# Three rows of a first sweep: transposing a normalised 512x128 row off TensorE, by 32x32 squares and a bounce through HBM

**Trace summary.** One profiled execution on the slowest core, in us unless ns is written; L12 is line 12 of the kernel. 1 busy time (PEld: TensorE's weight loads), 2 busy tenths in 40 slices (PEclk: granted clock), 3 DMA queues, 4 the chain that ended last, 5 costly groups with the idle time before them and its releaser, 6 DMA issues.

```text
span 959.6 us, 12918 instructions
## 1 busy us (share of the span) xinstructions
PE 946.9 (99%) x4164; PEld 755.5 (79%) x4164; DVE 694.7 (72%) x856; ACT 500.0 (52%) x620; POOL 32.6 (3%) x43
## 2 busy tenths in 40 slices
PE   7999999999999999999999999999999999999998
PEld 3466778888887788888888888888888888888887
DVE  5999989998986665555476665556765556588996
ACT  1266666666555454444454444345454444567874
POOL 0111011010110000000000000000000000000000
PEclk9999999999999999999999999999999999999999
DMA  8998989897674586676658666575676676669993
GB/s 339 407 370 317 349 302 350 300 311 268 218 239 152 215 282 227 208 252 223 198 179 305 236 232 227 188 240 187 229 261 232 227 238 222 208 217 314 412 395 116
DMA packets 83887, 249.30 MB, mean 260 GB/s; under 512 B 9200, under 2 KB 23024, under 8 KB 83824
## 3 DMA queue, kind: packets, MB, share of 16 engines
q1 hardware_dynamic: 76032, 232.10, 69.1%
q0 software_dynamic: 3520, 14.16, 4.2%
q10 hardware_dynamic: 4272, 2.23, 0.8%
HBM read 241.63 MB, written 6.82 MB: 259 GB/s over the span
## 4 chain that ended last, share of the span: by engine, by line
PE 96%; DMA 2%; ACT 1%; DVE 1%; SPq 0%; issue 0%; ACTq 0%; DVEq 0%
PE p_cur L937 18%; PE p_cur L939 17%; PE p_cur L938 17%; PE p_next L937 11%; PE p_next L939 11%; PE p_next L938 11%; PE p_cur L922 5%; DMA raw<-a_pieces 2%; PE p_first L1020 1%; PE p_rows L975 1%; PE p_turn L1009 1%; PE p_cur L960 1%; PE p_cur L959 1%; PE p_cur L961 1%; PE p_deg L986 1%; ACT a_hi L465 0%
## 5 line engine op out<-in xcount | busy, mean ns | idle before, releaser
L635 DVE TENSOR_TENSOR a_lo<-raw,a_hi 128x1024 fp32r<-128x1024 f32 x377 | 458.6, 1235 | 215.7 <-ACT a_hi L465 210.3
L465 ACT ACTIVATE a_hi<-raw 128x1024 fp32r<-128x1024 f32 x377 | 388.6, 1054 | 304.7 <-PE p_next L939 287.0
L937 PE MATMUL p_cur<-a_hi,v_hi 128*128 128x512 f32 x740 | 294.8, 398 | 0.4 <-issue 0.2
L939 PE MATMUL p_cur<-a_hi,v_lo 128*128 128x512 f32 x740 | 288.7, 390 | 0.0
L938 PE MATMUL p_cur<-a_lo,v_hi 128*128 128x512 f32 x740 | 288.3, 390 | 0.0
L937 PE MATMUL p_next<-a_hi,v_hi 128*128 128x512 f32 x448 | 177.8, 397 | 0.4 <-DVE v_lo L738 0.4
L939 PE MATMUL p_next<-a_hi,v_lo 128*128 128x512 f32 x448 | 174.6, 390 | 0.0
L938 PE MATMUL p_next<-a_lo,v_hi 128*128 128x512 f32 x448 | 174.4, 389 | 0.0
L937 PEld LDWEIGHTS p_cur<-a_hi,v_hi 128*128 128x128 f32 x740 | 139.0, 188 | 32.4 <-issue 4.0
L938 PEld LDWEIGHTS p_cur<-a_lo,v_hi 128*128 128x128 f32 x740 | 139.0, 188 | 30.9 <-issue 2.6
L939 PEld LDWEIGHTS p_cur<-a_hi,v_lo 128*128 128x128 f32 x740 | 138.9, 188 | 29.4
(11 more groups left out here) (127 smaller groups left out, 401.8 us busy)
## 6 DMA issues: line engine op xcount, KB each, us to landing
raw<-a_pieces SPq DMA_DIRECT2D x415, 512.0 KB, 4.7
nodes<-a_nodes POOLq DMA_DIRECT2D x12, 512.0 KB, 6.0
nodes<-a_nodes POOLq DMA_DIRECT2D x8, 640.0 KB, 7.6
bounce<-nat SPq DMA_DIRECT2D x18, 256.0 KB, 2.0
nat<-bounce SPq DMA_DIRECT2D x72, 64.0 KB, 2.0
vt<-x_t SPq DMA_DIRECT2D x8, 256.0 KB, 6.5
yt<-x_nat SPq DMA_DIRECT2D x7, 256.0 KB, 10.5
out<-nat ACTq DMA_DIRECT2D x7, 256.0 KB, 8.0
```

What stands on the lines that cost most here:

```text
L465: nc.scalar.activation(a_hi[:, slot(i), :], raw[:, i % RAW_SLOTS, :], ACT.Copy).then_inc(hi_ready, 1)
L635: nc.vector.tensor_tensor(a_lo[:, slot(i), :], raw[:, i % RAW_SLOTS, :], a_hi[:, slot(i), :].bitcast(F32), ALU.subtract).then_inc(lo_ready, 1)
L937: nc.tensor.matmul(bank[:], vh, hi, start=starts and t == 0, stop=False)
L939: ins = nc.tensor.matmul(bank[:], vl, hi, start=False, stop=ends and t == PT - 1)
```

**Old kernel.**

| | before |
|---|---|
| median of 3 runs | 961.07 us |
| profiled execution, and its span | 961.84 us, 959.6 us |
| PE busy | 946.9 us (99%) |
| DVE busy | 694.7 us (72%) |
| ACT busy | 500.0 us (52%) |
| chain that ended last | PE 96%, DMA 2%, ACT 1%, DVE 1% |
| 32x32-square transposes of 128x512 on DVE, later sweeps | 18, median 711 ns |
| `bounce<-nat`, issue to landing | 256.0 KB, 2.0 us |
| `nat<-bounce`, issue to landing | 64.0 KB each, 2.0 us |
| PE idle between 150 and 320 us, by its waits | 0.7 + 0.4 + 0.4 us |

**Computes.**

```python
A1  = a * A;  A1[diag] += 1 - a                      # a = alpha[0]
inv = 1 / A1.sum(axis=1)                              # 0 where the sum is 0
x   = layernorm(x + relu((inv[:, None] * A1 @ x) @ W.T + b))

t = [x, A @ x]                                        # Chebyshev terms, K = 5
for k in range(2, 5): t.append(2 * (A @ t[-1]) - t[-2])
out = layernorm(x + sum(coeff[k] * t[k] @ theta[k] for k in range(5)))
```

**Modification.** For the rows with g from 4 to 6 (the fifth to the seventh) of the first sweep, TensorE no longer transposes `nat` into `p_turn`. VectorE transposes the 32x32 squares of `nat` into `x_squares`, SyncE's queue writes that tile to HBM and reads it back with the squares in their places into `x_tiles`, and ScalarE copies it into `yt`, where it copied `p_turn` before. The two new tiles lie in the last 512 columns of the second halves of `v_hi` and `v_lo`, which only the eighth row fills. For these rows the normalisation stands at position 10 in place of 11, the squares at 11, the copy into `yt` at 21 (TensorE's turn stood at 15), and `first` at 23 in place of 19. The store is issued after the loads up to the 19th piece past the row's end, the fetches two pieces later. The order of the kernel's later sweeps, which already turn rows in this way, is left as it was.

```diff
@@ -103,6 +103,11 @@
     return NB <= g < (SWEEPS - 1) * NB and 1 <= g % NB <= NB - 2
 
 
+def x_by_queue(g):
+
+    return 4 <= g <= 6
+
+
 def plan_order(pieces, steps):
 
 
@@ -140,7 +145,8 @@
         if kind == "cur" and h == steps[pc["g"]]["last"]:
             g = pc["g"]
             if pc["s"] == 0:
-                stages = CLOSING_FIRST if g == 0 else CLOSING_LAST if g == NB - 1 else CLOSING[0]
+                stages = CLOSING_FIRST if g == 0 else CLOSING_LAST if g == NB - 1 else CLOSING_QUEUE if x_by_queue(g) \
+                    else CLOSING[0]
             elif g == len(steps) - 1:
                 stages = [(0, "tail")]
             elif by_queue(g):
@@ -168,11 +174,12 @@
 ]
 
 
+CLOSING_QUEUE = [(0, "deg"), (4, "w"), (6, "dev"), (7, "rstd"), (10, "norm"), (11, "squares"), (21, "x_land"), (23, "first")]
 CLOSING_FIRST = [(0, "deg"), (4, "w"), (6, "dev"), (7, "rstd"), (9, "norm"), (12, "turn"), (14, "first")]
 CLOSING_LAST = [(0, "deg"), (1, "w"), (1, "dev"), (1, "rstd"), (1, "norm"), (4, "turn"), (5, "first")]
 
 
-def graph_layers(nc, a_pieces, a_nodes, x_nat, x_t, alpha, w_t, b, theta, out, bounce):
+def graph_layers(nc, a_pieces, a_nodes, x_nat, x_t, alpha, w_t, b, theta, out, bounce, x_bounce):
     pieces, steps = plan_pieces()
     order = plan_order(pieces, steps)
     made_by = {(st["s"] + 1, st["n"]): st["g"] for st in steps}
@@ -207,7 +214,10 @@
     queue_rows = [g for g in range(len(steps)) if by_queue(g)]
     queue_at = {g: k for k, g in enumerate(queue_rows)}
 
-    turned_due = {g: sum(1 for q in range(g + 1) if q not in queue_at) for g in range(len(steps))}
+    turned_due = {g: sum(1 for q in range(g + 1) if q not in queue_at and not (q < NB and x_by_queue(q)))
+                  for g in range(len(steps))}
+    x_queue_rows = [g for g in range(NB) if x_by_queue(g)]
+    x_queue_at = {g: k for k, g in enumerate(x_queue_rows)}
     tail = range(len(pieces) - TAIL, len(pieces))
 
 
@@ -234,8 +244,13 @@
         raw = sb("raw", [P, RAW_SLOTS, PW])
         a_hi = sb("a_hi", [P, SPLIT_SLOTS, PW], F32R)
         a_lo = sb("a_lo", [P, SPLIT_SLOTS, PW], F32R)
+        v_hi_at = (nc.sbuf_base + 31) // 32 * 32
         v_hi = sb("v_hi", [P, 2, N], F32R)
+        v_lo_at = (nc.sbuf_base + 31) // 32 * 32
         v_lo = sb("v_lo", [P, 2, N], F32R)
+
+        x_squares = nc.alloc_sbuf_tensor_at("x_squares", [P, BLK], F32, offset=v_hi_at + 4 * (2 * N - BLK))
+        x_tiles = nc.alloc_sbuf_tensor_at("x_tiles", [P, BLK], F32, offset=v_lo_at + 4 * (2 * N - BLK))
         vt = sb("vt", [P, 2, N])
         yt = sb("yt", [P, N])
         th = sb("th", [P, K, P])
@@ -300,6 +315,7 @@
         first_done = sem("first_done")
         stored = [sem(f"stored{q}") for q in range(2)]
         squares_turned, bounced, landed = sem("squares_turned"), sem("bounced"), sem("landed")
+        x_squared, x_bounced, x_landed = sem("x_squared"), sem("x_bounced"), sem("x_landed")
         term_hi, term_lo, term_used = sem("term_hi"), sem("term_lo"), sem("term_used")
         final_hi, final_lo = sem("final_hi"), sem("final_lo")
         theta_hi, theta_lo = sem("theta_hi"), sem("theta_lo")
@@ -378,7 +394,29 @@
                         bounce.rearrange("(b n) (c e) -> c n b e", b=NSQ, c=NSQ)[c],
                     ).then_inc(landed, 16)
 
+            def send_x_squares(g):
+
+                sp.wait_ge(x_squared, x_queue_at[g] + 1)
+                sp.dma_start(x_bounce, x_squares[:]).then_inc(x_bounced, 16)
+
+            def fetch_x_tiles(g):
+
+                k = x_queue_at[g]
+                sp.wait_ge(x_bounced, 16 * (k + 1))
+                if k:
+                    sp.wait_ge(vt_copied, x_queue_rows[k - 1] + 1)
+                for c in range(NSQ):
+                    sp.dma_start(
+                        x_tiles[c * SQ:(c + 1) * SQ, :].rearrange("n (b e) -> n b e", b=NSQ),
+                        x_bounce.rearrange("(b n) (c e) -> c n b e", b=NSQ, c=NSQ)[c],
+                    ).then_inc(x_landed, 16)
+
             for i, pc in enumerate(pieces):
+                for g in x_queue_rows:
+                    if i == steps[g]["last"] + RAW_SLOTS + AHEAD + 7:
+                        send_x_squares(g)
+                    if i == steps[g]["last"] + RAW_SLOTS + AHEAD + 9:
+                        fetch_x_tiles(g)
                 for g in queue_rows:
                     if i == steps[g]["last"] + RAW_SLOTS + AHEAD:
                         move_squares(g)
@@ -576,6 +614,11 @@
                     normalise(q, p_out[q % 2])
                     act.wait_ge(nat_ready, MT * (q + 1))
                     act.dma_start(out[n], nat[:, q % 2, :].rearrange("p (t f) -> p t f", t=MT)).then_inc(stored[q % 2], 16)
+                elif kind == "x_land":
+                    act.wait_ge(x_landed, 16 * NSQ * (x_queue_at[g] + 1))
+                    nc.scalar.activation(by_square(yt[:, col(n)]),
+                                         x_tiles[:].rearrange("p (c t e) -> p c t e", t=MT, c=NSQ),
+                                         ACT.Copy).then_inc(vt_copied, 1)
                 elif kind == "turn" and s == 0:
                     act.wait_ge(turned, turned_due[g])
                     nc.scalar.copy(yt[:, col(n)], p_turn[:]).then_inc(vt_copied, 1)
@@ -706,8 +749,10 @@
                     dve.wait_ge(b_in, 16)
                 if g >= 1:
                     dve.wait_ge(nat_ready, MT * g)
-                if g >= 2:
-                    dve.wait_ge(turned, g - 1)
+                if g - 2 in x_queue_at:
+                    dve.wait_ge(x_squared, x_queue_at[g - 2] + 1)
+                elif g >= 2:
+                    dve.wait_ge(turned, turned_due[g - 2])
                 for t in range(MT):
                     ins = nc.vector.scalar_tensor_tensor(out=rows[:, t4(t)], in0=p_rows[:, t4(t)],
                                                          scalar=deg[:, 3, t:t + 1], in1=bb[:], op0=ALU.mult, op1=ALU.add)
@@ -863,6 +908,12 @@
                     variance(ln_index(g), p_out[g % 2])
                 elif kind == "rstd":
                     inverse_deviation(ln_index(g))
+                elif kind == "squares":
+                    dve.wait_ge(nat_ready, MT * (g + 1))
+                    if x_queue_at[g]:
+                        dve.wait_ge(x_bounced, 16 * x_queue_at[g])
+                    nc.vector.transpose(x_squares[:].rearrange("p (c t e) -> p c t e", t=MT, c=NSQ),
+                                        by_square(nat[:, g % 2, :])).then_inc(x_squared, 1)
                 elif kind == "turn" and g in queue_at:
                     k, s, n = queue_at[g], steps[g]["s"], steps[g]["n"]
                     dve.wait_ge(joined, g + 1)
@@ -1107,6 +1158,7 @@
             for name, a in arrays.items()]
     out = nc.dram_tensor("out", (NB, MT, P, P), F32, kind="ExternalOutput").ap()
     bounce = nc.dram_tensor("bounce", (P, BLK), F32, kind="Internal").ap()
-    graph_layers(nc, *args, out.rearrange("n t p f -> n p t f"), bounce)
+    x_bounce = nc.dram_tensor("x_bounce", (P, BLK), F32, kind="Internal").ap()
+    graph_layers(nc, *args, out.rearrange("n t p f -> n p t f"), bounce, x_bounce)
     r = run_bass_kernel_spmd(nc, [arrays], core_ids=[0])
     return r.results[0]["out"].reshape(N, P)
```

**Predicted.** TensorE was taken to bound the kernel, with VectorE hardly less loaded: 961.07 us less 1.3 us of TensorE issue time gives 959.7, plus 0.2 us leaking through makes 959.9 us, range 959.2 to 961.9 us.

**After the run.** New time over old: 1.0024, so close to no change.

The changed kernel took 964.34 us (median of 9 runs, 961.08 to 965.38) against 961.07 us for the kernel before (960.64 to 962.48 over 9 runs). The ratio is 1.0024, 95% interval 1.0015 to 1.0033: slower by 0.24%, where a gain of 0.12% was forecast. The changed kernel's runs are also spread wider. The profiled execution is a comparatively quick one, 962.32 us with a span of 960.1 us, so it shows only part of the loss; a second trace, further down, is of an execution of 965.22 us.

The account below looks back on a forecast made before the run.

Parts of the forecast that it names:

- TensorE's saving: Rows five to seven: three groups of four transposes leave TensorE, 0.45 us each with the slower restart, 1.3 us in all.
- what leaks through: Closing of rows five to seven: VectorE's squares (2.1 us) and their wait, mostly absorbed by splits running ahead; 0.2 us remains.
- transfers of 2.0 us each: Store to HBM and fetch back in rows five to seven: each transfer was taken to last 2.0 us.
- some 11 us of slack: Before ScalarE's copy in rows five to seven: about eight positions, near 11 us, for the transfers.
- The other side: Rows five to seven: squares not made up, or late fetch delays splits; TensorE waits 1.5 us a row; about 964 us.
- slower by over 0.2%: Whole kernel: outcome given a chance of 0.19, beside 0.72 for within 0.2% and 0.09 for faster.
- What was feared for: VectorE, under a microsecond idle per 30 us in places, might not make up three squares of 0.71 us and their wait.

**Why the prediction was wrong.**

**The main cause.** The normalised row comes back from HBM later than ScalarE wants to copy it. ScalarE has its work in one fixed order, so it stood still, 8.3 us in three rows in one trace and 11.3 us in another, and TensorE, which waits for that copy before it multiplies by theta, lost 1.0 and 3.7 us. With the store and fetches kept and only the wait for them taken away, the kernel took 960.44 us against 961.33 us for the kernel before in the same rounds (ratio 0.9993), where the changed kernel had 964.34 and 964.85 us (ratios 1.0024 and 1.0025). With the fetch put ahead of the two loads that stood between it and the store, the kernel took 961.21 us against 961.66 us, awaited trip and all.

**TensorE's saving was sized rightly.** The prediction took 0.45 us a row, from the distances between matmul starts, not the 1.1 us that four transposes of 0.27 us seem to be. Without the trip, the time between two products with W was 40.84 us against 41.31, and 39.46 against 39.93: 0.47 us a row, twice. For three rows that is 1.4 us, 0.15% of the kernel, so there was little to set against any wait.

**The step that failed** is the 0.2 us allowed for what leaks through. It rested on transfers of 2.0 us each within some 11 us of slack. Both sides were off:
- The 2.0 us came from the later sweeps. In the first sweep the stores took 2.2, 5.5 and 5.1 us to land, and the fetches 4.3 us in the median. Two 512 KB loads, issued in between on the same queue, made the fetches late: with these behind it, a fetch landed in 2.0 us in the median. The page "DMA: Bandwidth & Descriptors" of the Trainium skill, under "Queues, rings and completion order", says that each DMA engine consumes the descriptors of a ring in their order; by that rule a fetch stands behind loads issued ahead of it, and the two landings, 4.3 and 2.0 us, agree.
- The two transfers are not all of the trip. The fetch can be issued only when the store has landed, the last of its four parts goes out 1.3 us after the first, and the copy waits for that one, which landed in 5.0 to 6.5 us. So the whole trip took 10.1 to 12.3 us in one trace and up to 13.4 us in the other, where twice 2.0 us had been reckoned.
- The slack was counted in positions of TensorE's work and was shorter, since ScalarE runs ahead of TensorE: with nothing to wait for, ScalarE came to its copy 8.0, 11.1 and 8.2 us after the store's issue, in place of some 11 us. With the copy moved three positions back, ScalarE's waits for the trip were gone and the kernel took 961.53 us, 1.0005 of the kernel before.

**The other side was named, and its price was right in part by luck.** The prediction gave as its strongest rival that VectorE cannot make up the squares, or that the fetch queues behind loads and ScalarE, waiting for it, delays the splits of the pieces; TensorE then loses some 1.5 us in each of three rows and the kernel takes about 964 us. The fetch did queue behind loads, and ScalarE did wait for it. But TensorE stood at the product with theta, which needs the copy, and in neither trace for the split of a piece, and it waited 0.4, 0.6 and 0 us in the three rows of one trace and 1.7, 1.7 and 0.4 us in those of the other. All that is slower by over 0.2% had been given 0.19. The 2.0 us that spoke against it had been read in the later sweeps only.

**What was feared for and did not matter.** VectorE took its three squares (0.70 us each) without a wait of TensorE: with store and fetches left out and the squares kept, TensorE had no wait for a piece in these rows. The additional traffic cost nothing that shows: the time from one row's product with W to the next is the same with and without it within 0.03 us. The moved positions cost nothing: the kernel before with its positions moved alone took 961.06 us against 961.33 us.

**What stays open.** In three traces, two of the changed kernel and the one with the fetch ahead of the loads, TensorE lost a further 0.9 to 1.8 us between the products with W of the fifth and the sixth row, most of it before the first squares. It is not the order of the instructions, since a kernel with the same order up to that place does not have it, and it does not by itself make the 3.3 us: the kernel with the fetch ahead of the loads has it in a trace of 961.35 us, and shows no loss in its runs. What makes it is open. Why the stores of the first sweep took 2.2 to 5.5 us was not tried either: no run moved the loads ahead of the store. The trace of the changed kernel makes these loads the first suspect: the store was issued 1.6, 0.3 and 0.2 us behind a load and landed in 2.2, 5.5 and 5.1 us, while in the later sweeps it was issued 3.2 us or more behind one and landed in 2.0 us in 14 cases of 18. Nor did a run part the loads' place in the queue from the work that they give the DMA engines. Even with the trip in time or left out, none of the kernels is shown to be faster than the kernel before: each interval of a ratio holds 1, so TensorE's saving is seen in the traces alone.

**What to carry to other kernels.**

Before an operation is moved off the bounding engine to a path through memory, compare two numbers of the stretch in question: the whole time from the first issue to the consumer, with what the queue carries ahead of each transfer, and the time after which the consumer, left alone, would arrive. A landing time from a quieter stage of the same kernel is not a price. Where an in-order engine waits for a transfer, place the dependent transfers side by side in the queue, or the wait later, and count the gain by distances between starts, since 0.45 us a row leaves no room for a wait.

**What the runs showed of the hardware.**

The landing of a 64 KB fetch in 128-byte runs depended on what was issued on its queue shortly before: 4.3 us in the median with two loads of 512 KB ahead of it, 2.0 us with these behind it, in the same stretch of the same kernel. Holding that queue for 13.0 us in all left no wait for the loads of pieces behind it. Four transposes of 0.27 us each cost TensorE 0.47 us in the flow of matmuls.
